# Layer 1 in a new order of its step, with layer norm's two products in one operation, and other transfers between the layers

### Which function is being tuned?

```python
hidden = einsum('bchw,oc->bohw', gn(x), w_hidden)             # 64 -> 4E channels
hdw = conv_3x3_depthwise(hidden, w_dw)
q, k, v, v_value = split(hdw, 4, axis=1)
qf, kf = rfft2(patch(q)), rfft2(patch(k))                     # 8 x 8 patches
vf = replace_denormals(rfft2(patch(v)) * fft_param)
# amplitudes |qf kf|, |vf| and phases arg(qf) - arg(kf), arg(vf), crossed:
out1 = irfft2(|vf|      at phase qk)
out2 = irfft2(|qf * kf| at phase v)
out3 = irfft2(|qf * kf| at phase qk)
out_j = layernorm_over_channels(unpatch(out_j))
x = x + einsum(concat(v_value * out1, v_value * out2, v_value * out3), w_proj)
```

### What was edited?

- Layer 1, TensorE: a round was inverse DFT, convolution of two blocks with their ninth taps, the other two with theirs, transposition, DFT, projection. It becomes: full taps of all four blocks, all four ninth taps, transposition, inverse DFT, DFT, projection. Inverse DFT and layer norm are now those of step m-2, transposition and projection those of m-3. The PSUM banks are dealt out anew.
- Layer 1, VectorE: the rounds are reordered. The product of deviations and v_value (three operations on 304 columns) and the product with the reciprocal deviation (three more) become twelve operations of 76 columns that do both. The squared norms' product moves to the norms, the two ratios become one operation, and the sum of logarithms needs one addition in place of two.
- Layer 1, ScalarE: the rounds are reordered, the logarithm covers two parts in place of three, and the normalisation of rows walks through its operands with columns outside and rows inside.
- Between the layers: from the fifth chunk on, x is loaded again into the image's own place, so that a load needn't wait for a store; the first rows of layer 1 are loaded before the last four chunks are stored, their upper pad row is made on chip, and the next image's first two chunks are loaded before the last rows of output are stored.

```diff
-        conv_bank = (0, 1, 4, 0)
-        dft_bank = (4, 3, 2, 4, 3, 2)
-        cat_bank = (2, 3, 1)
+        conv_bank = (0, 1, 2, 3)
+        dft_bank = (2, 3, 0, 1, 2, 3)
+        cat_bank = (4, 0, 1)
...
-                def load_again(j, k):
+                def chunk_at(j, q, ring):
+                    half = slice(64 * q, 64 * q + 64)
+                    return pairs(xring[half, (j + 1) % 4, :]) if ring else img[half, bass.ds(j * 8 - 32, 8), :]
+                def load_again(j, k, ring=False):
                     for q in range(2):
-                        sp.dma_start(pairs(xring[64 * q:64 * q + 64, k, :]),
-                                     xv[q, :, bass.ds(j * 8, 8), :]).then_inc(xr_sems[k], 16)
-                def store_x1(j, k):
+                        sp.dma_start(chunk_at(j, q, ring), xv[q, :, bass.ds(j * 8, 8), :]).then_inc(xr_sems[k], 16)
+                def added(j):
                     for par in range(2):
                         sp.wait_ge(x1_done[par], b * (UNITS // 2) + j * 2 + 2)
+                def store_x1(j, k, ring=False):
                     for q in range(2):
                         sp.dma_start(x1v[q, :, bass.ds(j * 8, 8), :],
-                                     pairs(xring[64 * q:64 * q + 64, k, :])).then_inc(x1_stored[k], 16)
+                                     chunk_at(j, q, ring)).then_inc(x1_stored[k], 16)
                 sp.wait_ge(sac_done, b + 1)
                 for j in range(3):
-                    load_again(j, j + 1)
+                    load_again(j, j + 1, ring=True)
                 for par in range(2):
                     sp.wait_ge(out2_done[par], b * (UNITS // 2) + UNITS // 2)
-                load_again(3, 0)
-                with sp.Fori(0, N_CHUNKS // 4 - 1) as i:
+                load_again(3, 0, ring=True)
+                for j in range(4):
+                    added(j)
+                    load_again(4 + j, (j + 1) % 4)
+                    store_x1(j, (j + 1) % 4, ring=True)
+                with sp.Fori(1, N_CHUNKS // 4 - 1) as i:
                     for j in range(4):
-                        k = (j + 1) % 4
-                        store_x1(i * 4 + j, k)
-                        sp.wait_ge(st3_done, b * UNITS + i * 16 + (4 * j + 4))
-                        sp.wait_ge(x1_stored[k], b * 128 + i * 32 + 32)
-                        load_again(i * 4 + (j + 4), k)
-                for j in range(4):
-                    store_x1(N_CHUNKS - 4 + j, (j + 1) % 4)
-                sp.wait_ge(pad_done, b + 1)
-                for k in range(4):
-                    sp.wait_ge(x1_stored[k], b * 128 + 128)
-                for r in (H + 1, 0):
-                    sp.dma_start(x1d[bass.ds(b, 1), :, r:r + 1, :].rearrange("o c r w -> (o c) (r w)"),
-                                 padrow[:, :]).then_inc(pad_stored, 16)
-                sp.wait_ge(pad_stored, b * 32 + 32)
-                sp.wait_ge(ln_ready, b + 1)
+                        added(i * 4 + j)
+                        load_again(i * 4 + (j + 4), (j + 1) % 4)
+                        store_x1(i * 4 + j, (j + 1) % 4)
...
                 def load_rows(j):
                     for half, a, dy in ((0, 0, 0), (1, 0, 1), (0, 1, 2), (1, 1, 2)):
-                        sp.dma_start(xraw[64 * half:64 * half + 64, a],
-                                     sv[:, bass.ds(j * 8 + dy, 8), :]).then_inc(xp_done, 16)
+                        top = 1 if isinstance(j, int) and j == 0 and dy == 0 else 0
+                        sp.dma_start(xraw[64 * half:64 * half + 64, a, top:P],
+                                     sv[:, bass.ds(j * 8 + (dy + top), P - top), :]).then_inc(xp_done, 16)
...
+                for k in range(4):
+                    sp.wait_ge(x1_stored[k], b * 128 + 96)
                 load_rows(0)
+                for j in range(4):
+                    added(N_CHUNKS - 4 + j)
+                    store_x1(N_CHUNKS - 4 + j, (j + 1) % 4)
                 for k in range(2):
                     load_residual(k, k)
+                for k in range(4):
+                    sp.wait_ge(x1_stored[k], b * 128 + 128)
+                sp.wait_ge(pad_done, b + 1)
+                sp.dma_start(x1d[bass.ds(b, 1), :, H + 1:H + 2, :].rearrange("o c r w -> (o c) (r w)"),
+                             padrow[:, :]).then_inc(pad_stored, 16)
+                sp.wait_ge(pad_stored, b * 16 + 16)
...
                 for k in range(2):
                     turn(PROWS // 2 - 1, k, k == 0)
+                sp.wait_ge(yp_done, b * PROWS + PROWS)
+                for k in range(2):
+                    load_x(following, k, k)
                 for k in range(2):
                     store_rows(PROWS - 2 + k, k)
+                sp.sem_inc(image_done, 1)
...
-                def conv(n, t, row, pair):
+                def conv(n, t, row):
                     k = (t // SBROW) % 2
-                    if t % SBROW == 0 and pair == 0:
+                    if t % SBROW == 0:
                         pe.wait_ge(yp_done, b * PROWS + row + 1)
                     def pixels(q, rows, a, dx):
                         at = HW * (q // 2) + 32 * (t % SBROW) + 16 * (q % 2) + dx
                         return ynorm[rows, k, a, at:at + 16, :].rearrange("p w r -> p (w r)")
-                    for h in range(2):
-                        q = 2 * pair + h
+                    for q in range(BLK):
                         o = psum[:, conv_bank[q], 0:E4]
-                        if q < 2 and t >= 1:
-                            pe.wait_ge(hdw_done, b * 4 * NSB + 4 * n - 2 * q)
-                        if q == 1 and t >= 5:
-                            pe.wait_ge(ft_done, b * EMPTIED + tout(n - 1, t - 1, 2) + 1)
-                        if q == 2 and 1 <= t:
-                            pe.wait_ge(ft_done, b * EMPTIED + out_(n - 1, t - 1, 3) + 1)
-                        if q == 2 and t >= 5:
-                            pe.wait_ge(res_done, b * NSB + n - 4)
-                        if q == 3:
-                            pe.wait_ge(hdw_done, b * 4 * NSB + 4 * n + 1)
+                        if t >= 1 and q < 2:
+                            pe.wait_ge(ft_done, b * EMPTIED + out_(n - 1, t - 1, 2 + q) + 1)
+                        if t >= 1 and q >= 2:
+                            pe.wait_ge(vft_done, b * 2 * NSB + 2 * n - 3 + q)
                         for dx in range(3):
                             mm(o, pixels(q, slice(0, 128), 0, dx), WA[:, dx, :], start=(dx == 0), stop=False)
                         mm(o, pixels(q, slice(0, 128), 1, 0), WB[:, 0, :], start=False, stop=False)
...
                 def dft(n, t):
@@ -670,14 +680,10 @@
                     pe.wait_ge(hdw_done, b * 4 * NSB + 4 * n + 4)
                     for k in range(6):
-                        if k == 0:
-                            pe.wait_ge(hdw_done, b * 4 * NSB + 4 * n + 3)
-                        if k in (1, 2) and t >= 4:
-                            pe.wait_ge(ft_done, b * EMPTIED + tout(n, t, 2 - k) + 1)
-                        if k in (1, 2) and 1 <= t < 4:
-                            pe.wait_ge(vft_done, b * 2 * NSB + 2 * n - 2 + k)
-                        if k >= 3:
...
@@ -686,12 +692,18 @@
                     pe.wait_ge(cat_done, b * NSB + n + 1)
                     pe.wait_ge(vcp_done, b * NSB + n + 1)
-                    pe.wait_ge(vft_done, b * 2 * NSB + (2 * m if s < NSB else 2 * NSB))
-                    if t >= 1 and s >= NSB:
-                        pe.wait_ge(ft_done, b * EMPTIED + tout(m, s, 0))
-                    if s < NSB:
-                        pe.wait_ge(hdw_done, b * 4 * NSB + 4 * m + 2)
                     for k, rows in enumerate(rows3):
+                        if k == 0 and t >= 1:
+                            pe.wait_ge(res_done, b * NSB + n)
+                        if k >= 1 and s < NSB:
+                            pe.wait_ge(hdw_done, b * 4 * NSB + 4 * m + k)
+                        if k >= 1 and s == NSB:
+                            pe.wait_ge(ft_done, b * EMPTIED + out_(m - 1, s - 1, 3) + 1)
...
                 def project(n, t, m, s):
-                    pe.wait_ge(ft_done, b * EMPTIED + (out_(m, s, 3) if s < NSB else tout(m, s, 2)) + 1)
-                    if s >= NSB:
-                        pe.wait_ge(res_done, b * NSB + n)
...
                 def layer1(m, s, g):
                     row = m // SBROW if isinstance(m, int) else g * 2 + (s % LBODY) // SBROW
-                    if 3 <= s < NSB + 3:
-                        idft(m - 3, s - 3)
                     if s < NSB:
-                        conv(m, s, row, 0)
-                        conv(m, s, row, 1)
-                    if s >= 4:
-                        transpose_cat(m - 4, s - 4, m, s)
+                        conv(m, s, row)
+                    if s >= 3:
+                        transpose_cat(m - 3, s - 3, m, s)
+                    if 2 <= s < NSB + 2:
+                        idft(m - 2, s - 2)
                     if s < NSB:
```

(164 more changed lines are left out.)

32 lines of the change are left out of this document (17 added, 15 removed).

### What does the profiler show before the change?

The page is one execution under the profiler, slowest core; times in us unless marked ns, Lnnn a source line. Parts: engine busy times, 40 slices in busy tenths (PEclk is TensorE's granted clock), DMA queues, the critical chain, the costliest instruction groups (busy, mean ns, idle before and its releaser), DMA issues.

```text
span 28631.2 us, 398486 instructions
## 1 busy us (share of the span) xinstructions
PE 25972.5 (91%) x108858; PEld 15841.0 (55%) x108858; DVE 24261.6 (85%) x45752; ACT 19333.8 (68%) x32088; POOL 1432.6 (5%) x1028
## 2 busy tenths in 40 slices
PE   6699996999969999699996999969999699996999
PEld 2466644666446664466644666446664466644666
DVE  6699986999869998699986999869998699986998
ACT  4577765777657776577765777557775577766776
POOL 0100001000010001100011000110001100011000
PEclk9899998999989999899998999989999899998999
DMA  2222212222122221322113221132211321113221
GB/s 49 68 47 46 47 31 71 47 45 47 27 71 47 45 47 27 75 46 48 43 26 77 45 47 43 27 75 46 47 43 27 80 47 45 39 26 80 47 45 40
DMA packets 1186123, 1378.47 MB, mean 48 GB/s; under 512 B 52266, under 2 KB 1118870, under 8 KB 1118998
## 3 DMA queue, kind: packets, MB, share of 16 engines
q1 hardware_dynamic: 1185687, 1373.67, 20.8%
HBM read 1102.53 MB, written 270.86 MB: 48 GB/s over the span
## 4 chain that ended last, share of the span: by engine, by line
issue 84%; PE 8%; DMA 3%; POOL 2%; ACT 2%; SPq 1%; ACTq 0%; DVE 0%; POOLq 0%; DVEq 0%
DMA x_scratch<-arena 2%; PE psum L660 2%; POOL arena L959 2%; PE psum L681 1%; PE psum L632 1%; ACT arena L840 1%; PE psum L610 1%; PE psum L707 1%; PE psum L661 1%; PE psum L633 1%; SPq L407 0%; PE psum L665 0%; ACT arena L807 0%; ACT arena L906 0%; SPq L414 0%
## 5 line engine op out<-in xcount | busy, mean ns | idle before, releaser
L660 PE MATMUL psum<-WA,arena 128*128 128x304 f32 x24576 | 7091.5, 425 | 269.4 <-ACT arena L840 238.3
L660 PEld LDWEIGHTS psum<-WA,arena 128*128 128x128 f32 x24576 | 4595.3, 190 | 2190.2 <-issue 670.6
L889 ACT ACTIVATE arena<-arena 128x304 f32<-128x304 f32 x3072 | 1403.3, 457 | 2897.3 <-DVE arena L1321 2897.3
L840 ACT ACTIVATE arena<-arena,cols 64x2048 f32<-64x2048 f32 (+1 forms) x768 | 3196.6, 4164 | 134.8 <-DMA arena<-x_scratch 128.1
L1147 DVE SCALAR_TENSOR_TENSOR arena<-arena,tap_w 128x512 f32<-128x512 f32 x4096 | 3094.7, 756 | 145.4
L850 ACT ACTIVATE arena<-psum 128x304 f32<-128x304 f32 x4096 | 1529.7, 425 | 2030.2 <-PE psum L665 2024.1
L661 PE MATMUL psum<-WB,arena 128*128 128x304 f32 x8192 | 2770.7, 420 | 0.0
L1239 DVE SCALAR_TENSOR_TENSOR arena<-arena 80x1216 f32<-80x1216 f32 (+1 forms) x2048 | 2164.9, 1096 | 246.6 <-ACT arena L857 245.6
L681 PE MATMUL psum<-arena,FR 128*80 128x304 f32 x6144 | 2136.6, 430 | 186.6 <-ACT arena L850 166.3
L1286 DVE TENSOR_TENSOR arena<-psum,param 80x304 f32<-80x304 f32 x2048 | 961.8, 471 | 1542.9 <-PE psum L681 1499.5
L681 PE MATMUL psum<-arena,FI 128*80 128x304 f32 x6144 | 2153.3, 432 | 114.6 <-ACT arena L906 108.7
(11 more groups left out here) (163 smaller groups left out, 43396.0 us busy)
## 6 DMA issues: line engine op xcount, KB each, us to landing
arena<-x_scratch SPq DMA_DIRECT2D x1024, 512.0 KB, 7.4
arena<-in_x SPq DMA_DIRECT2D x800, 512.0 KB, 6.2
x_scratch<-arena SPq DMA_DIRECT2D x256, 512.0 KB, 6.8
arena<-x_scratch SPq DMA_DIRECT2D x512, 256.0 KB, 3.9
out<-arena SPq DMA_DIRECT2D x512, 256.0 KB, 3.3
arena<-band_scratch SPq DMA_DIRECT2D x8, 1344.0 KB, 5.7
band_scratch<-arena SPq DMA_DIRECT2D x1, 1344.0 KB, 4.8
x_scratch<-padrow SPq DMA_DIRECT2D x16, 64.0 KB, 2.0
```

What stands on the lines that cost most here:

```text
L660: mm(o, pixels(q, slice(0, 128), 0, dx), WA[:, dx, :], start=(dx == 0), stop=False)
L840: i = fn(ynorm[p0:p1, k, a, w0:w0 + W, :].rearrange("p w r -> p r w"), xraw[p0:p1, a], ACT.Identity, bias=shift[p0:p1], scale=cols[p0:p1, ...
```

### What were the times without the change?

| what | value |
|---|---|
| median of 3 runs | 28628.43 us |
| the profiled execution's own time | 28632.99 us |
| its span in the trace | 28631.2 us |
| TensorE busy / VectorE busy / ScalarE busy | 91% / 85% / 68% |
| mean granted clock of TensorE | 0.96 |
| one image | 3579 us (span / 8) |

### What was predicted before the run?

TensorE was taken to set layer 1's pace, busy 98.8 of 100 us. Sum: 28628 - 310 - 410 - 200 - 100 - 80 = 27528 us, leaned to 27500 for shorter lag and reversed normalisation access; range 27150 to 27930.

### Did it help?

Change in run time: -5.0%.

The changed kernel took 27198.69 us (median of 4, 27192.19 to 27206.16), against 28628.47 us for the kernel before on the same chip: a ratio of 0.950, with a 95% interval of 0.9484 to 0.9517, or 1430 us less.

The account below looks back on a forecast made before the run.

Parts of the forecast that it names:

- the two mechanisms on TensorE: Layer 1 on TensorE: four ninth taps in one block, 310 us in all; inverse DFT ahead of DFT covering waits, 410 us.
- Ninth taps in one block: Layer 1, TensorE: four ninth taps together take 1.3 us against 1.6 for two pairs; 0.3 us a step, 310 us.
- The inverse DFT in front of the DFT: Layer 1, TensorE: covers the second DFT product's wait for ScalarE and small waits; 0.4 us a step, 410 us.
- the strongest way to a slower kernel: Layer 1: VectorE's statistics wait for the inverse DFT, closing a 20.8 us loop; time near 29170 us; chance of slower 0.03.
- VectorE and ScalarE were to stay under 19 us a round: Layer 1: VectorE loses two small operations; it and ScalarE stay under the 19 us of a step.
- The twelve products: Layer 1, VectorE: twelve products at about 0.15 us each cost less than the six they replace.
- Layer 0's residual: Layer 0: with reloads into the image, a chunk falls from 10.27 to 8.3 us; 25 us an image, 200 in all.
- The first row load: Before layer 1: load no longer waits for statistics; about 13 of 15.95 us before the first normalisation go, 100 in all.
- The end of an image and the drain: Between images and at the end: the next image's early load and shorter drain give 10 us each time, 80 in all.

### Why was the prediction right, and where its terms were off?

It forecast 27500 us, within 27150 to 27930; the kernel took 27199 us. The direction and the two mechanisms on TensorE were right, and each term of the sum was off. The gain was forecast at 1100 us before rounding down to 27500, and it was 1430.

**The main cause.** TensorE sets layer 1's round, and the new order takes its gaps out: the round went from 19.82 to 18.87 us, 0.94 us in each of 1024 rounds, 964 us of the 1430. With layer 1 alone put back to its old form the kernel took 28232.5 us, 1034 us more. But the order needs a lighter VectorE beside it: with VectorE's old small operations for the norms the round stood at 19.21 us and the kernel took 27542.0 us. So some 690 us come with the order, and 343 us are those that the savings on VectorE let through. What the banks, ScalarE's order and the reversed access of the normalisation have of the 690 was not tried apart; the twelve operations neither save nor cost much. The rest of the 1430 us, some 390, is the transfers', 338 of it in layer 0's residual.

**Ninth taps in one block, forecast at 0.3 us a round.** Right, and a little small: with the taps put back in pairs, and nothing else, the round grew by 0.38 us and the kernel by 355 us. The 0.71 us from the start of a pair to the start of the next full tap leave out what the pair costs its neighbours: of the 0.38 us about half is in the ninth taps (1.42 against 1.23 us) and half in the full taps around them (8.58 against 8.38).

**The inverse DFT in front of the DFT, forecast at 0.4 us a round for ScalarE's wait and small ones.** The wait of 0.39 us for ScalarE did go (the DFT's part fell from 3.60 to 3.21 us). The small waits had next to nothing in the sum, and one of them was 0.20 us (the transposition's part, 1.57 to 1.37 us): in the kernel before, the DFT's first product behind the transposition also waited, for the emptying of the convolution's bank (L850). The loading of its weights shows it:

```profile
2513.70 0.22 PEld L681 LDWEIGHTS psum<-arena,FR 128*80 128x80 f32 x2 [0.33 <-ACT arena L850]
```

So this term was mis-sized: 0.59 us a round by the medians, some 0.54 by the means, in place of 0.4, or 550 to 600 us in place of 410. (The 0.10 us that the inverse DFT's part lost is no gain of its own. The first product group behind the projection takes 0.10 us more in both kernels; before it was the inverse DFT's, now it is the full taps'.)

The reason given was also too narrow. With the inverse DFT behind the DFT, and the other two engines' rounds changed to fit, the kernel took 29469.1 us; of the 2.2 us that the round grew, 0.29 stood in the DFT's part and 1.70 at the transposition, because VectorE ended late. The prediction had named such a loop, through VectorE's statistics, the guards and ScalarE's squares, as the strongest way to a slower kernel, with a step of 20.8 us, 0.9 us over the kernel before. The order as written avoids it (18.87 us). In that experiment a loop through the same operations closed at 21.09 us, 1.3 us over the kernel before, so that the price named was not far off.

**VectorE and ScalarE were to stay under 19 us a round.** This held: VectorE was busy 17.9 us a round, and TensorE had no gap. But no term of the sum priced it, and the margin was far thinner than 17.9 against 19 looks. With the norms' small operations put back VectorE was busy 18.3 us a round (95.2% of 19.21), 0.4 us more than in the changed kernel, and that set the round. The share of an engine in a loop that passes through two others has to be read with its waits; here 0.9 us a round was not filled, 0.36 of it waits for TensorE and the rest short gaps between its operations.

**The twelve products were to cost less than the six.** Wrong: 0.15 us each was taken, 0.22 us measured (2.59 us for twelve, against 2.49 us for six), and with the six put back the kernel took 27165.9 us, 33 us less, which is not clear of noise. The 0.15 us fits the other kind of operation, of two tensors: three in a row on 304 columns were issued every 0.385 us, and a column costs 1.04 ns (1216 columns took 1413 ns and 608 took 778), so that an estimate for 76 columns is 0.385 - 228 x 0.00104 = 0.148 us. The twelve are of a scalar column and two tensors, and that kind costs more. The Trainium skill, VectorE: DVE Perf Modes, in its section on the TRN2 errata, lists 58 cycles plus the columns, at 0.96 GHz, for operations that read and write SBUF. An estimate by that line would be (58 + 76) / 0.96 = 0.14 us; this trace has 0.21 us from one start to the next, and the measurement decides.

**Layer 0's residual, forecast at 25 us an image.** The mechanism was right, the size was 40 (42 as the mean of the eight images): a chunk takes 7.0 us and not 8.3. The prediction gives no row for its 8.3 us; for the four transfers of 512 KB of a chunk it comes to some 250 GB/s, near the 244 GB/s that the trace before moved from 1160 to 1180 us. With loads and stores both queued the trace after shows 299 GB/s (1060 to 1120 us), against 203 (1060 to 1160 us) in the kernel before.

**The first row load, forecast at 13 us an image.** This step failed: the way to layer 1's first product took 31.2 us after 31.6, and nothing of the 100 us came. Taking the load's wait for the statistics away did not take away the transfers. In the kernel before, the last stores had landed at most 5 us after the start of the statistics' product (1182.76 us), since the pad rows' own store, which waits for them, was issued at 1187.71:

```profile
1187.71 1.20 SPq L439 DMA_DIRECT2D x_scratch<-padrow  x2
```

In the changed kernel the early load stands ahead of the last four chunks' stores in the same queue, and they landed 18.9 us after that product (1160.66 against 1141.81 us); the new pad row waits for them. The transfers ran at 312 GB/s meanwhile (1140 to 1160 us). With the stores put first the kernel took 27146.4 us and the way 25.9 us; then the row load itself ended last. So the term was worth some 6 us an image, and not 13, even with the stores first.

**The end of an image and the drain, forecast at 10 us.** Near: 6.7 us at the end of an image, and some 6 us more inside layer 1 (126.2 us an image, of which 128 rounds make 120.4), which fits the shorter pipeline but was not tried by itself.

The first row load was forecast 100 us too high; the waits in front of the DFT were some 150 too low, the residual 140 and the ninth taps 45. These cancel in part, and that the time fell inside the range, 49 us above its lower end, is partly luck: with the stores put first alone, which mended about half of the row load's term, the kernel took 27146.4 us, just below the range.

### What carries over to other kernels?

Where one engine is busy 99% of a loop, count its gaps from start to start by part, all of them: here the cost of entering and leaving the ninth taps' form once more (0.4 us) and two waits of the DFT (0.2 and 0.4 us by the medians) made 0.94 us of a mean round of 19.8. Before the gaps are taken out, ask which loop through the other engines is the next one, with its waits: VectorE, 91% busy in the kernel before, became the limit when the gaps were out and it had 0.4 us a round more to do than in the changed kernel. And a transfer that is moved forward stands ahead of another; look whether something else waits for that one.

### What did the runs show of the hardware?

Products of 64 rows on opposite halves overlap in pairs, and entering and leaving this form costs time. A block of two takes 0.71 us from start to next, a block of four 1.23, so that two more products cost 0.52 us, the time of one full product (0.51), and the first pair 0.20 us more. The neighbours pay too: the last full product takes 0.60 us to the start of the block (2404.05 to 2404.65) instead of 0.51, and the first group of full products behind a pair takes 1.64 us instead of 1.53 (2507.11 to 2508.75 against 2502.21 to 2503.74 in the kernel before). The weight loads show it:

```profile
2404.65 0.81 PEld L675 LDWEIGHTS psum<-WB,arena 64*128 64x128 f32 x8 [0.41 <-issue]
2405.88 1.26 PEld L708 LDWEIGHTS psum<-consts,arena 128*128 128x128 f32 x12 [0.41 <-issue]
```

In the full taps the loads run ahead of their products (2403.79 against 2404.05 above); at both ends of the block they begin with the first product. The Trainium skill, TensorEngine Tiling (Array Packing), under Key Properties, says that changing the tiling mode drains TensorE; the lost time at both ends of the block agrees with it, and here a block that was saved gave back 0.38 us.

A two-tensor operation on 304 columns was issued every 0.39 us and takes 470 ns by itself, a scalar-and-two-tensors one on 76 columns every 0.21 us at 293 ns: a quarter of the columns, in an operation of the second kind, took more than half the time.
